# A residual convolution chain with a block-fit stage: the fit's sums, products and selection rearranged, and copies, transfers and stores moved between engines

### What is the reference?

```python
def conv_block(x, w1, b1, w2, b2):            # layers 0, 1 and 3
    out = relu(conv2d_same(x, w1, b1))
    return conv2d_same(out, w2, b2) + x

def fit_block(x):                             # layer 2
    x_left = pad(x[..., :W - 1], left by one column)
    xc = x - x_left
    In_max = abs(xc).max()                    # over all images
    x1 = part_quant1(xc, In_max, 8)           # round(x / lsb) * lsb
    d1 = x1[0] cut into 64 x 64 blocks of 8 x 8, as [block, channel, 64]
    a_base = [channel 0, channel 1, ones]     # per block
    p = inv(a_base a_base^T) a_base d         # least squares, per block
    r1 = part_quant1(a_base^T p, In_max, 8)
    loss_sum = ((d1 - r1) ** 2).sum(-1)
    rr = where(loss_sum <= 10 and not flat, r1, d1)
    return rr + x_left
```

### Which lines change?

The difference of the first stage stays on GpSimd, and the transfers that fill `x_seam` there are issued from GpSimd's queue and no longer from SyncE's. In the fit stage both products are computed on GpSimd (VectorE keeps the very first one alone), the sums of TensorE add the eight rows of the blocks, reading 512 contiguous columns, and VectorE adds the eight columns that remain (before, TensorE read every eighth column and VectorE added the rows); the selection of the chunk before stands behind both halves of the fits and no longer between them, there are three fit buffers where there were two, ScalarE quantises the chunk after next behind the second half, and coefficients and selection take fewer instructions. In the last stage VectorE makes the copies of `x_seam_b` that GpSimd made, and GpSimd issues all the stores, where SyncE issued half of them; SyncE keeps the loads.

In the first stage:

```diff
-            def input_seam(n, at, rounds):
...
-            for q in (32, 96):
-                sp.dma_start(x_seam[q:q + 32, 0, :, MIDDLE], zeros[q:q + 32, :, :]).then_inc(x_seamed[0], 16)
...
-            for n in range(2):
-                input_seam(n, n, 1)
...
-                if at + 2 < n_units:
-                    input_seam(s + 2, at + 2, quot(2 + XR, XR))
                 if at + 3 < n_units:
                     load(s + 3, at + 3)
...
+            def input_seam(n, at, rounds):
+
+                if at >= XR - 1:
+                    pool.wait_ge(conv_done[0], n - XR + 2)
+                    pool.sem_inc(pool_begun, 1)
+                pool.wait_ge(x_in[at % XR], 128 * rounds)
+                pool.sem_inc(pool_begun, 1)
+                for p in range(2):
+                    if at + p < n_units:
+                        for q in (32 * p, 64 + 32 * p):
+                            pool.dma_start(x_seam[q:q + 32, (at + p) % XR, :, MIDDLE],
+                                         x_rows[q:q + 32, at % XR, :, MIDDLE]).then_inc(x_seamed[(at + p) % XR], 16)
+
+            for q in (32, 96):
+                pool.dma_start(x_seam[q:q + 32, 0, :, MIDDLE], zeros[q:q + 32, :, :]).then_inc(x_seamed[0], 16)
+            for n in range(2):
+                input_seam(n, n, 1)
+
             def step(s, at, quot):
                 if at >= 4 and at - 4 < n_units:
                     difference(s - 4, at - 4, lambda d: quot(d - 4, XR))
+                if at + 2 < n_units:
+                    input_seam(s + 2, at + 2, quot(2 + XR, XR))
```

In the fit stage (the renaming of buffers, the geometry of the blocks, which is computed once, the longer computation of the coefficients that is replaced, and the stores are left out):

```diff
-        fit = sb("fit_q", [128, 2, RC, WH])
+        fit = sb("fit_q", [128, 3, RC, WH])
...
-        sums = [ctx.enter_context(nc.psum_tensor(f"sum{k}", [128, BLK, CB], F32)) for k in range(4)]
+        sums = [ctx.enter_context(nc.psum_tensor(f"sum{k}", [128, CC, WH], F32)) for k in range(4)]
...
-                step(n, n % 2)
+                step(n, n % 3)
...
-            def product(n):
-                pool.wait_ge(prod_ready[0], n + 1)
+            def product(n, a):
+
+                pool.wait_ge(d_ready, n + 1)
                 if n >= 1:
-                    pool.wait_ge(summed, 3 * n)
+                    pool.wait_ge(summed, 3 * n - 1 + a)
                 by_row, shape = "p (r c) w -> p r c w", [128, BLK, CC, WH]
-                a2 = base[:, :, :].rearrange(by_row, c=CC)[:, :, 1:2, :]
-                pool.tensor_tensor(prod[1][:, :, :].rearrange(by_row, c=CC),
+                given = base[:, :, :].rearrange(by_row, c=CC)[:, :, a:a + 1, :]
+                pool.tensor_tensor(prod[a][:, :, :].rearrange(by_row, c=CC),
                                    d[:, n % 3, :, :].bitcast(F32).rearrange(by_row, c=CC),
-                                   a2.broadcast_to(shape), ALU.mult) \
-                    .then_inc(prod_ready[1], 1)
+                                   given.broadcast_to(shape), ALU.mult) \
+                    .then_inc(prod_ready[a], 1)
 
             def step(n, r):
                 if n + 1 < NCH:
-                    product(n + 1)
+                    product(n + 1, 0)
+                    product(n + 1, 1)
                 for half, part in enumerate(HALVES):
                     pool.wait_ge(fit_rounded, 2 * n + 1 + half)
...
-                    if half == 0 and n + 2 < NCH:
+                    if half == 1 and n + 2 < NCH:
...
             pe.wait_ge(ready, N_READY)
 
-            def columns(out, t, unit):
-                cells = t.rearrange("p rc (b k) -> p (rc b) k", k=BLK)
-                for k in range(BLK):
-                    last = pe.matmul(out.rearrange("p r n -> p (r n)"), unit, cells[:, :, k],
-                                     start=k == 0, stop=k == BLK - 1)
+            def add_rows(out, t, rows, unit):
+
+                for r in rows:
+                    last = pe.matmul(out[:, :, :], unit, t[:, CC * r:CC * (r + 1), :],
+                                     start=r == 0, stop=r == BLK - 1)
                 return last
 
-            ROW_HALVES = (slice(0, BLK // 2), slice(BLK // 2, BLK))
+            ROW_HALVES = (range(BLK // 2), range(BLK // 2, BLK))
 
             def moments(n):
                 pe.wait_ge(d_ready, n + 1)
                 if n >= 1:
                     pe.wait_ge(mom_ready, 3 * n)
-                columns(sums[2][:, :, :], d[:, n % 3, :, :], ident_r[:, :]).then_inc(summed, 1)
+                add_rows(sums[2], d[:, n % 3, :, :], range(BLK), ident_r[:, :]).then_inc(summed, 1)
                 for a in range(2):
                     pe.wait_ge(prod_ready[a], n + 1)
-                    columns(sums[a][:, :, :], prod[a][:, :, :], ident[:, :]).then_inc(summed, 1)
+                    add_rows(sums[a], prod[a], range(BLK), ident[:, :]).then_inc(summed, 1)
 
             def sum_loss(n, half):
                 pe.wait_ge(squared, 2 * n + 1 + half)
                 if half == 0 and n >= 1:
                     pe.wait_ge(kept, n)
-                columns(sums[3][:, ROW_HALVES[half], :], miss[:, HALVES[half], :], ident[:, :]).then_inc(loss_summed, 1)
...
-                                    sums[a][:, :, :].rearrange("p r n -> p n r"), AX.X, ALU.add) \
+                                    sums[a][:, :, :].rearrange("p c (b k) -> p (c b) k", k=BLK), AX.X, ALU.add) \
...
+                g3 = mom[:, 2, :, :]
+                tt(tmp, mom[:, 2:3, :, :].broadcast_to([128, 2, CC, NB]), both(0), ALU.mult)
+                tt(cen[:, :, :, :], mom[:, 0:2, :, :], tmp, ALU.subtract)
+                v.tensor_tensor(coef[:, 0:2, :, :], cen[:, :, :, :], both(2), ALU.mult).then_inc(chain, 1)
+                for a in range(2):
+                    v.tensor_tensor(tmp[:, a, :, :], cen[:, 1 - a, :, :], over_c(geo_p[:, 4:5, :]), ALU.mult) \
+                        .then_inc(chain, 1)
+                count[0] += 3
+                dve.wait_ge(chain, count[0])
+                tt(coef[:, 0:2, :, :], coef[:, 0:2, :, :], tmp, ALU.subtract)
+                tt(tmp, coef[:, 0:2, :, :], both(0), ALU.mult)
+                then(v.scalar_tensor_tensor(coef[:, 2, :, :], g3, 1.0 / NPX, tmp[:, 0, :, :], ALU.mult, ALU.subtract))
+                tt(coef[:, 2, :, :], coef[:, 2, :, :], tmp[:, 1, :, :], ALU.subtract)
+                keep = geo_p[:, 5:6, :].rearrange("p a (c b) -> p a c b", c=1).broadcast_to([128, 3, CC, NB])
+                then(v.copy_predicated(coef[:, :, :, :], keep.bitcast(I32), mom[:, :, :, :]))
                 if n >= 1:
...
                 then(v.tensor_reduce(loss.rearrange("p c b -> p (c b)"),
-                                     sums[3][:, :, :].rearrange("p r n -> p n r"), AX.X, ALU.add))
-
-                ts(loss, loss, LOSS_TH, ALU.is_le)
-                ts(loss, loss, -1.0, ALU.mult, 1.0, ALU.add)
-                tt(loss, loss, over_c(flat[:, :, :]), ALU.max)
+                                     sums[3][:, :, :].rearrange("p c (b k) -> p (c b) k", k=BLK), AX.X, ALU.add))
+
+                then(v.scalar_tensor_tensor(loss, loss, LOSS_TH, over_c(flat[:, :, :]), ALU.is_le, ALU.is_le))
                 v.copy_predicated(cells(fit[:, r, :, :]), by_block(loss.bitcast(I32)),
                                   cells(d[:, n % 3, :, :].bitcast(F32))).then_inc(kept, 1)
                 dve.wait_ge(kept, n + 1)
 
             def fits(n, r, half):
...
             def step(n, r):
-                if n + 1 < NCH:
-                    product(n + 1)
                 fits(n, r, 0)
+                fits(n, r, 1)
                 if n >= 1:
-                    select(n - 1, 1 - r)
-                fits(n, r, 1)
+                    select(n - 1, (n - 1) % 3)
                 if n + 1 < NCH:
                     coefficients(n + 1)
```

In the last stage:

```diff
             def step(s, at, _):
-                if at >= 3 and at - 3 < n_units:
-                    store(sp, 0, s - 3, at - 3)
                 if at + 4 < n_units:
...
-            def even_seam(n, at):
-                pool.wait_ge(x_ready, n + 1)
...
-            for n in range(2):
-                even_seam(n, n)
-
             def step(s, at, _):
-                if at + 2 < n_units:
-                    even_seam(s + 2, at + 2)
                 if at >= 3 and at - 3 < n_units:
-                    store(pool, 1, s - 3, at - 3)
+                    for u in range(2):
+                        store(pool, u, s - 3, at - 3)
...
+            def even_seam(n, at):
+
+                dve.wait_ge(x_ready, n + 1)
+                if at >= 1:
+                    dve.wait_ge(x_seam_odd, n)
+                if at >= XR:
+                    dve.wait_ge(conv_done[0], n - XR + 1)
+                for q in (0, 64):
+                    v.tensor_copy(x_seam[q:q + 32, at % XR, :, MIDDLE], x_rows[q:q + 32, at % LR, :, MIDDLE]) \
+                        .then_inc(x_seamed, 1)
...
             def step(s, at, quot):
                 if at + 2 < n_units:
...
                     for q in (0, 64):
```

(71 more changed lines are left out.)

### What does the profiler show before the change?

One profiled execution on the slowest core, in us unless ns is written; L12 is line 12 of the kernel. 1 busy time (PEld: TensorE's weight loads), 2 busy tenths in 40 slices (PEclk: granted clock), 3 DMA queues, 4 the chain that ended last, 5 costly groups with the idle time before them and its releaser, 6 DMA issues. The chain is left out here.

```text
span 4718.9 us, 183561 instructions
## 1 busy us (share of the span) xinstructions
PE 4455.3 (94%) x74592; PEld 1769.3 (37%) x74592; DVE 3477.9 (74%) x3850; ACT 2343.6 (50%) x2130; POOL 1830.5 (39%) x1837
## 2 busy tenths in 40 slices
PE   7999999999999999999999987995999999999998
PEld 2333333333333344444444422232433333333333
DVE  4777777777767777777777766775888887888886
ACT  3444444444445444554555433432555555555554
POOL 1111111111111111111111112332888888888887
PEclk9999999999999999999999998997999999999999
DMA  4555555555555555555555542423778777777776
GB/s 115 158 157 156 155 157 158 158 158 158 156 153 153 147 148 150 150 149 148 148 148 148 147 133 54 97 64 95 227 240 241 242 239 244 235 237 240 238 240 188
DMA packets 489386, 793.38 MB, mean 168 GB/s; under 512 B 103088, under 2 KB 135856, under 8 KB 489264
## 3 DMA queue, kind: packets, MB, share of 16 engines
q1 hardware_dynamic: 456496, 724.46, 53.6%
q0 software_dynamic: 32768, 67.17, 4.9%
HBM read 352.92 MB, written 301.99 MB: 139 GB/s over the span
## 5 line engine op out<-in xcount | busy, mean ns | idle before, releaser
L85 PE MATMUL ps<-h_rows,weights 64*32 64x512 f32 x12288 | 1450.4, 590 | 8.9 <-DVE h_seam L344 8.9
L85 PE MATMUL ps<-h_seam,weights 64*32 64x512 f32 x12288 | 1434.8, 590 | 0.0
L238 POOL TENSOR_TENSOR dw<-ow 128x1024 f32<-128x1024 f32 x256 | 484.8, 1894 | 2328.9 <-DVE ow L361 2328.9
L344 DVE COPY h_seam<-h_rows 32x1024 f32<-32x1024 f32 x1032 | 705.0, 683 | 740.1 <-ACT h_rows L308 723.9
L308 ACT ACTIVATE h_rows<-ps,bias_t 128x1024 f32<-128x1024 f32 x508 | 566.0, 1114 | 926.2 <-PE ps L85 921.2
L85 PEld LDWEIGHTS ps<-h_rows,weights 64*32 64x32 f32 x12288 | 551.5, 106 | 767.4 <-issue 767.2
L85 PE MATMUL ps<-x_seam,weights 64*32 64x512 f32 x6192 | 734.4, 595 | 98.1 <-DMA x_seam<-x_rows 85.8
L885 POOL COPY x_seam_b<-x_rows_b 32x1024 f32<-32x1024 f32 x516 | 681.8, 1321 | 213.6 <-DVE x_rows_b L983 194.8
L85 PE MATMUL ps_b<-h_rows_b,weights 64*32 64x512 f32 x6144 | 718.1, 590 | 43.3 <-DVE h_seam_b L997 40.9
L85 PE MATMUL ps_b<-x_seam_b,weights 64*32 64x512 f32 x6192 | 727.2, 591 | 29.5 <-POOL x_seam_b L885 29.5
L85 PE MATMUL ps<-x_rows,weights 64*32 64x512 f32 x6192 | 732.7, 596 | 0.0
(11 more groups left out here) (109 smaller groups left out, 5340.9 us busy)
## 6 DMA issues: line engine op xcount, KB each, us to landing
x_seam<-x_rows SPq DMA_DIRECT2D x1030, 128.0 KB, 2.5
x_rows<-x_in SPq DMA_DIRECT2D x2048, 64.0 KB, 2.3
layer_rows<-ow SPq DMA_DIRECT2D x256, 512.0 KB, 3.3
left<-layer_rows SPq DMA_DIRECT2D x256, 512.0 KB, 4.3
fit<-layer_rows SPq DMA_DIRECT2D x512, 128.0 KB, 4.0
out<-ow_b SPq DMA_DIRECT2D x1024, 64.0 KB, 2.4
out<-ow_b POOLq DMA_DIRECT2D x1024, 64.0 KB, 2.1
layer_differences<-dw SPq DMA_DIRECT2D x128, 128.0 KB, 2.9
```

The source lines that it names most:

```text
L85: last = pe.matmul(ps[32 * c:32 * c + 32, a, :], weights[64 * a:64 * a + 64, k, p, kw, :], src[64 * a:64 * a + 64, e, OFF - 1 + kw:OFF - 1 ...
L238: pool.tensor_tensor(dw[:, slot, :, :], ow[:, slot, :, MIDDLE], ow[:, slot, :, OFF - 1:OFF + W - 1], ALU.subtract).then_inc(d_ready, 1)
L344: v.tensor_copy(seam[q:q + 32, slot, :, MIDDLE], rows[q:q + 32, r, :, MIDDLE]).then_inc(done, 1)
```

### How long did it take before?

| what | value |
|---|---|
| median of 3 runs | 4719.66 us (4719.4 to 4722.96) |
| the profiled execution | 4720.6 us, span 4718.9 us |
| TensorE matmul busy | 4455.3 us (94%) |
| VectorE busy | 3477.9 us (74%) |
| ScalarE busy | 2343.6 us (50%) |
| GpSimd busy | 1830.5 us (39%) |
| first stage | 0 to about 2833 us |
| fit stage | about 2833 to 3285 us |
| last stage | about 3285 to 4719 us |

### Did it help?

The edit saved 6.0% of the run time.

The kernel took 4436.4 us (4433.28 to 4437.41, 4 runs) after 4721.15 us before, a ratio of 0.9396 with an interval of 0.9379 to 0.9412: 285 us less, where 188 were forecast and 4460 was the lower end of the range.

What follows compares the result with a forecast made beforehand. The prediction took TensorE, without idle time, to bound the fit stage, and TensorE's waits to be the gain in the convolution stages. Savings of 118 + 50 + 20 = 188 us gave 4535 us, range 4460 to 4625.

Steps and rivals of the forecast that it cites:

- these three sources: Fit stage: reading by rows, 118 us saved; first stage: seam transfers on GpSimd's queue, 50; last stage: loads not behind stores, 20.
- Its last sum: Whole kernel: savings of 118 + 50 + 20 = 188 us, giving a forecast time of 4535 us.
- The fit stage, forecast at 118 us saved: Fit stage: TensorE stops setting the pace once it reads by rows; about 98 us plus some 20 us saved.
- Seven periods: Fit stage: chunks fall from 47 us to 33 us each with the hand-overs, about 98 us saved over seven periods.
- the first sums and the tail: Fit stage: first sums, shorter and without the wait for VectorE's product, and the tail save some 20 us more.
- The first stage, forecast at 50 us: First stage: most of TensorE's 85.8 us seam wait after the start goes with GpSimd's own queue, about 50 us.
- The last stage, forecast at 20 us: Last stage: loads no longer queue behind stores; TensorE is idle 20 of 700 us; 20 us of gain.
- The way to a slower kernel: Last stage: GpSimd's issues stretch to 0.8 us, 258 units of 6.4 us eat all gains, about 4790 us; chance of slower 0.04.

### Why was the prediction right in direction and too small?

The main cause of the 285 us: in both convolution stages TensorE had waited, in most units, for rows that came late because SyncE's queue of transfers could not issue them sooner, and in the fit stage TensorE's strided reading had set the length of every chunk; the change took all three away. The seam transfers on GpSimd's queue, put alone into the kernel before, saved 118 us (4606.6 us). Half of the last stage's stores, put back on SyncE in the kernel after, cost 64 us (4500.1 us). The strided sums, put back there, cost 96 us (4532.8 us).

The forecast named these three sources, and one step of it failed: in the two convolution stages it took the idle time that TensorE's records show as all that there was to gain, 50 and 20 us, where 116 and 64 us came. (Its last sum is also 3 us off: 188 less than 4719.7 are 4532 and not 4535; nothing hangs on that.)

- **The fit stage, forecast at 118 us saved, gave 107.** The reason given holds: TensorE had no idle time, a sum of 512 columns fell from 1.85 to 0.90 us, and the chunk from 47.6 us to 34.5 us, where 33 were forecast. Seven periods gave 81 us where 98 were forecast (the first of them took 46.5 us), the first sums and the tail 26 us where 20 were. The trace puts the period of 34.5 us down to ScalarE, which the forecast left out. Its order in time after shows a loop that is as long as the period:

```profile
2904.79 3.79 ACT L536 ACTIVATE d<-raw,q 128x4096 fp32r<-128x4096 f32 x1
2909.53 1.91 ACT L541 ACTIVATE miss<-miss 128x2048 f32<-128x2048 f32 x1 [0.96 <-POOL miss L484]
2920.71 3.82 ACT L526 ACTIVATE raw<-raw,q 128x4096 f32<-128x4096 f32 x1 [9.27 <-DMA raw<-layer_differences]
2924.43 4.20 ACT L526 ACTIVATE fit_q<-fit_q,q 128x2048 f32<-128x2048 f32 x2
2933.27 1.91 ACT L541 ACTIVATE miss<-miss 128x2048 f32<-128x2048 f32 x1 [4.64 <-POOL miss L484]
2935.09 4.21 ACT L526 ACTIVATE fit_q<-fit_q,q 128x2048 f32<-128x2048 f32 x2
2939.20 3.79 ACT L536 ACTIVATE d<-raw,q 128x4096 fp32r<-128x4096 f32 x1
```

  From one quantising (L536) to the next are 34.4 us. Once it is done, the next chunk's raw data are loaded, and ScalarE stands 9.27 us for them; the rounding of a fit half that VectorE finished earlier stands behind that wait, and 4.64 us of waiting for GpSimd's subtraction lie in the loop too. That this loop sets the period is read from the trace; no run took it apart. The first chunk's coefficients also lost some 14 us to two small operations of VectorE (below).

- **The first stage, forecast at 50 us, gave 116.** The right queue was named, but the step that sized it took TensorE's recorded wait for the seams, 85.8 us with the start and 57.7 us between 30 and 2650 us, as all there was to gain. The length of a unit showed the loss: 10.85 us in the first group of images and 10.60 in the second, against 10.31 once nothing is waited for, and (10.77 - 10.34) x 255 = 110 us by the means of all units, plus 9 us at the start and less 4 at the end. The recorded idle time is short because the records of matmuls overlap. In the kernel before, around one such stall:

```profile
1004.94 0.63 PE L85 MATMUL ps<-h_rows,weights 64*32 64x512 f32 x2
...
1005.01 0.59 PE L85 MATMUL ps<-h_seam,weights 64*32 64x512 f32 x1
1006.10 0.59 PE L85 MATMUL ps<-x_seam,weights 64*32 64x512 f32 x1 [0.50 <-DMA x_seam<-x_rows]
...
1006.53 0.59 PE L85 MATMUL ps<-x_seam,weights 64*32 64x512 f32 x1
```

  A record lasts 0.59 us, but rounds of eight tiles start 0.43 us apart (1006.10, 1006.53). The stall lengthened the distance from one round to the next, 1004.94 to 1006.10, from 0.43 to 1.16 us, a loss of 0.73, and 0.50 us are shown as idle; a loss under some 0.23 us would not be shown at all. From 100 to 1300 us 107 such distances are too long, by 59.7 us together, and 34.2 us of that are shown as idle; from 1500 to 2600 us 25 of 75 stalls show no idle time. The Trainium skill says, in "Perfetto Trace Analysis" (Identifying the Most-Contended Engine), that matmul busy share is a poor measure of the distance from the limit, since matmuls are pipelined. The traces here agree: with the seam transfers alone moved, TensorE's busy time from 100 to 1300 us rose by 2.7% while 4.9% more matmuls were done.

- **What held the unit of the first stage was a loop, not a lack of issue time.** On SyncE's queue came eight loads (5.88 us), a gap for their landing, which the stores filled (2.00 us), four seam transfers that need the landed rows (2.64 us) and a hand-over to the next loads (0.34 us): 10.86 us, the length of the unit. In the second group of images, which stores no differences, SyncE waited for the landing already in the kernel before, 61.7 us from 1500 to 2650 us, and units took 10.60 us. Moving the two stores away instead of the seam transfers took two issues (1.2 us) per unit off the queue and made the kernel slower, 4833 us: from 100 to 1300 us SyncE then waited 159 us for the landing where it had been 0.6 us, in every unit, and its other issues took 0.68 us more per unit, for a cause that stays open. Of the two moves only the one that took the seam transfers out of the loop let the next loads go without that wait.

- **The last stage, forecast at 20 us, gave 64.** The forecast gave the reason, loads that no longer queue behind stores, but again took TensorE's recorded idle time, 20 of 700 us, as the measure of the gain, while the unit went from 5.43 to 5.19 us; the distances between rounds of matmuls show 35 us lost in those 700. The chain of waits said it before: taken from 3900 to 3925 us, half of it was SyncE's issuing of stores (L841) and a third its issuing of loads (L855, L853), and the page of the profile gave SyncE's queue 23% of the span.

```profile
by line: SPq L841 50.4%; SPq L855 19.2%; issue 16.6%; SPq L853 13.9%; SPq L46 0.7%; SPq L852 0.4%; SPq L837 0.3%
```

  After, the chain from 3400 to 3420 us is TensorE's alone. VectorE's copies did fall from 1.02 to 0.70 us each, as forecast, but with half of the stores back on SyncE and the copies still at 0.70 us the gain was gone (4500.1 us).

- **The way to a slower kernel, GpSimd's issues at 0.8 us each beside VectorE's copies, did not come.** They took 0.60 us instead of 0.52, 4.8 us per unit of 5.19: close, but not the limit. The Trainium skill warns of it in "SBUF — State Buffer" (Who interferes with whom): transfers issued by GpSimd can be held up by VectorE's copies. The trace shows a mild form of that at most, with the landing at 2.7 us instead of 2.1.

### What carries over to other kernels?

Size a stall that comes once per unit of a loop by the distance between the starts of equal units, beside a stretch or a count that shows the undisturbed distance, and not by the idle time in the records: here 58 us of recorded wait stood for a loss of 110 us. Where a transfer waits on its queue for one issued just ahead of it, look for the loop that these two close; taking the waiting transfer to another queue opens it, while clearing the queue of other work need not help. When the limiting engine is relieved, go through all the others for the loop that comes next: in the fit stage it was, by the trace, ScalarE with the loads of its raw data.

### What did the runs show of the hardware?

**Strided reading by TensorE.** With a step of eight float32 elements, a product of 512 columns took 1.85 us, and 0.90 us with contiguous columns; the convolutions' contiguous columns cost 0.88. The Trainium skill, "SBUF — State Buffer" (in the section on the DMA port swizzle), states that reading with steps beyond a 16-byte line pays a penalty; here the step of 32 bytes went with a factor of two for TensorE; no other step was run.

**Small operations of VectorE beside a product of GpSimd.** After the change the two products of the second chunk run on GpSimd from 2748.35 to 2766.01 us, one behind the other, while VectorE computes the geometry of the first chunk. VectorE's order in time:

```profile
2751.69 5.56 DVE L644 TENSOR_SCALAR geo<-mom 128x64 f32<-128x64 f32 x1
2757.28 8.77 DVE L640 TENSOR_TENSOR small<-mom 128x32 f32<-128x32 f32 x1
```

Operations of the same shapes take 0.19 us elsewhere. The first ended as GpSimd's first product did (about 2757.2), the second as its second did (about 2766.0). The Trainium skill, "SBUF — State Buffer" (Who interferes with whom), has the two engines share a pair of ports that one of them holds for a whole instruction, and the rows agree with that; no run isolated it.

**The clock where TensorE waits.** In the fit stage the granted clock was 1.00 from 2937 to 3225 us before, without idle time, and 0.85 on average after. The sums of one half of the loss took 3.70 us at a granted clock of 1.00 and 5.88 us behind 6.97 us of idle time, where the first 4.4 us ran at 0.50, that is 1.2 instead of 2.4 GHz. By the trace both lay off the loop that sets the period.
